# A GNN layer kernel: row gathers issued up to twelve groups ahead instead of four, with another wait ahead of the first

## What was changed

The first gather waits for the transposed source indices instead of the last copy of p rows, and from then on a group's gathers wait for the group twelve before it, the depth of the ring, not four.

```diff
-AHEAD = 4
 LATE = 2
@@ gpsimd
             pool.wait_ge(q_st, 16 * (HX // GT))
-            pool.wait_ge(p_ev, HX // GT)
+            pool.wait_ge(tr_copied, 1)
 
 
             for g in range(G):
-                if g >= AHEAD:
-                    pool.wait_ge(m1_done, g - AHEAD + 1)
+                if g >= RING:
+                    pool.wait_ge(m1_done, g - RING + 1)
                 for j in range(GT):
                     t = GT * g + j
                     pool.indirect_dma_start(qg[:, g % RING, j, :], None, q_tab[:, :], IOA(ap=src_ti[:, t:t + 1], axis=0)).then_inc(q_ld[g % RING], 16)
```

## The computation

```python
h = x @ W1 + b1
h_i = h[dst]
h_j = h[src]
e = jnp.concatenate([h_i, h_j - h_i], axis=-1)
m = jax.nn.relu(e @ W2 + b2)
m = jax.nn.relu(m @ W3 + b3)
out = jax.ops.segment_max(m, dst, num_segments=N_NODES)
x = _layernorm(x + jax.nn.relu(out), axis=-1)
# second layer: segment_sum(edge_weight[:, None] * x[src], dst) @ W.T + b, then the same residual and norm
```

## Where the time went without the edit

| | us |
|---|---|
| median of 3 runs | 2605.1 (2599.45 to 2607.84) |
| profiled execution, own time | 2607.84 |
| its span | 2606.1 |
| PE busy | 1951.5 (75%) |
| DVE busy | 1618.1 (62%) |
| POOL busy | 1278.6 (49%) |
| ACT busy | 817.4 (31%) |

### Its profile

One profiled execution on the slowest core, in us unless ns is written; L12 is line 12 of the kernel. 1 busy time (PEld: TensorE's weight loads), 2 busy tenths in 40 slices (PEclk: granted clock), 3 DMA queues, 4 the chain that ended last, 5 costly groups with the idle time before them and its releaser, 6 DMA issues.

```text
span 2606.1 us, 62039 instructions
## 1 busy us (share of the span) xinstructions
PE 1951.5 (75%) x15568; PEld 1707.5 (66%) x15568; DVE 1618.1 (62%) x4450; ACT 817.4 (31%) x2385; POOL 1278.6 (49%) x1300
## 2 busy tenths in 40 slices
PE   4657777777777777777774478888788887788884
PEld 4645565555555556555553478778788887788884
DVE  3546666676676766666669454444444444688887
ACT  0422333333232333323331244554445454000003
POOL 6246566666666666666655245555555555100000
PEclk7879899999999999999896699999999999899997
DMA  4245555555555555555552256666666666788885
GB/s 116 79 117 149 139 150 147 150 149 148 148 150 152 146 150 147 149 152 147 151 144 61 68 187 211 207 215 210 202 212 208 213 210 210 238 268 266 261 266 175
DMA packets 534341, 447.34 MB, mean 172 GB/s; under 512 B 64731, under 2 KB 499383, under 8 KB 534240
## 3 DMA queue, kind: packets, MB, share of 16 engines
q1 hardware_dynamic: 342788, 208.10, 29.1%
q0 software_dynamic: 53312, 138.17, 16.8%
q10 hardware_dynamic: 138140, 100.06, 12.8%
HBM read 300.43 MB, written 145.64 MB: 171 GB/s over the span
## 4 chain that ended last, share of the span: by engine, by line
PE 45%; issue 19%; DVE 9%; another core or an unknown queue 9%; SPq 9%; ACT 3%; DVEq 2%; DMA 1%; ACTq 1%; POOL 0%; POOLq 0%
SPq L495 6%; PE t_ps L1461 5%; PE z_ps L1461 5%; PE z_ps L1386 5%; PE t_ps L1395 4%; PE m_ps L1485 4%; PE m_ps L1373 4%; PE m_ps L1374 4%; PE z_ps L1485 3%; PE t_ps L1485 2%; DVE run L990 2%; DVEq L1182 1%; DVE whole L968 1%; SPq L491 1%
## 5 line engine op out<-in xcount | busy, mean ns | idle before, releaser
L424 POOL DMA_INDIRECT whole<-q_tab,src_ti x784 | 763.1, 973 | 504.5 <-remote 254.2
L441 POOL DMA_INDIRECT tab<-whole,row_at x392 | 407.5, 1039 | 364.1 <-ACT whole L699 193.9
L1120 DVE TENSOR_SCALAR whole<-row_bc,node_id 128x768 f32<-128x768 uint8 x392 | 231.3, 632 | 401.0 <-DMA row_bc<-rel_tab 145.1
L1461 PE MATMUL z_ps<-win,whole 128*128 128x128 f32 x2352 | 300.1, 285 | 72.4 <-issue 26.6
L1373 PE MATMUL m_ps<-ident,whole 128*128 128x128 f32 x1568 | 326.6, 292 | 33.5 <-issue 21.3
L636 ACT ACTIVATE m<-m_ps,bias 128x512 f32<-128x512 f32 x196 | 134.7, 687 | 681.8 <-remote 653.1
L1461 PE MATMUL t_ps<-win,whole 128*128 128x128 f32 x2352 | 302.6, 286 | 52.6 <-issue 33.9
L1461 PEld LDWEIGHTS z_ps<-win,whole 128*128 128x128 f32 x2352 | 280.7, 197 | 78.3 <-issue 46.0
L1461 PEld LDWEIGHTS t_ps<-win,whole 128*128 128x128 f32 x2352 | 282.8, 198 | 58.6 <-issue 37.7
L1374 PE MATMUL m_ps<-oh,win 128*128 128x128 f32 x1568 | 318.3, 286 | 1.4 <-issue 1.4
L1373 PEld LDWEIGHTS m_ps<-ident,whole 128*128 128x128 f32 x1568 | 260.0, 207 | 73.2 <-issue 73.0
(11 more groups left out here) (277 smaller groups left out, 3126.3 us busy)
## 6 DMA issues: line engine op xcount, KB each, us to landing
win<-p_tab SPq DMA_DIRECT2D x784, 64.0 KB
seg_tab<-run_e ACTq DMA_DIRECT2D x196, 256.0 KB
win<-xw_tab SPq DMA_DIRECT2D x784, 64.0 KB
whole<-tab SPq DMA_DIRECT2D x220, 200.0 KB
whole<-tab ACTq DMA_DIRECT2D x220, 200.0 KB
row_bc<-seg_row_tab SPq DMA_DIRECT2D x196, 128.0 KB
row_bc<-rel_tab SPq DMA_DIRECT2D x196, 96.0 KB
whole<-q_tab,src_ti POOLq DMA_INDIRECT x784
```

Of the source, the lines that this page charges most:

```text
L424: pool.indirect_dma_start(qg[:, g % RING, j, :], None, q_tab[:, :], IOA(ap=src_ti[:, t:t + 1], axis=0)).then_inc(q_ld[g % RING], 16)
L441: pool.indirect_dma_start(tab[:, :], IOA(ap=row_at[0:FR, k:k + 1], axis=0), fat[0:FR, k % RR, :], None).then_inc(fat_st[k % RR], 16)
L1120: last = V.tensor_scalar(pick[:, s, j, :], row_bc[:, r, 0:GK * SLOTS], node_id[:, j:j + 1], None, ALU.is_equal)
L1461: last = mm(fat_bank[s][0:FR, c, q * P:(q + 1) * P], lhsT=pick[:, s, j, (c * SL + q) * FR:(c * SL + q + 1) * FR], rhs=win[:, r % UN, CK * ...
```

## Timing with the edit

The edit cost 0.92% of the run time.

The changed kernel took 2626.2 us (median of 6 runs, 2616.1 to 2632.9), the kernel before 2602.3 us (2596.3 to 2607.8): ratio 1.0092, 95% interval 1.0064 to 1.0120. It is slower, by 24 us or 0.9%. The profiled execution has a span of 2631.6 us, 25.5 more than before.

The account below looks back on a forecast made before the run. The prediction took the ring of TensorE and ScalarE as the limit, unchanged by the change. Steady state 0, at most 2 or 3 us off at the start and +1 to +4 us summed to about 0: 2605 us, range 2590 to 2616.

Parts of the forecast that it names:

- The step that failed: Stage of the gathers, steady state: with a lead of twelve GpSimd runs ahead once, then waits as before; 0 us.
- The second step: Stage of the gathers, 6.2 us per group: TensorE and ScalarE waiting on each other are the limit, which the change leaves alone.
- The third step: Start, before the first ReLU: at most 2 or 3 us come off; gathers beside VectorE's counting and placing add 1 to 4.
- the sum of about 0: Whole kernel: steady state 0 us, at most 2 or 3 us off at the start, against +1 to +4 us on VectorE.
- The faster case: TensorE's 47.7 us idle ahead of L1373 are late gathers: 64 us could go, to about 2541 us; chance of faster 0.19.
- The strongest slower case: Early gathers on the path of VectorE, at the start, put at 2614 us; chance of slower 0.15.

## Review

### Why the prediction was wrong

**The main cause.** GpSimd issued 48 gathers in one unbroken series of 60 us, because a lead of twelve groups lets it, and beside such a series the other engines nearly stand still. Such a hold-up at the start, less what the last groups win, makes the 24 us (2626.2 us against 2602.3). With the early first gather this fell on the placing of the p rows, on which the first group waits: the first ReLU came at 218.7 us instead of 162.7. With the lead of twelve alone, the first gather at its old place, the kernel took 2629.7 us against 2600.3 (ratio 1.0111): its series was of 52 gathers, and the hold-up stood between the first and the second ReLU, 58 us apart instead of 15. With the early first gather and a lead of four it took 2602.3 us (ratio 1.0006). With the full change and pauses of about 2 us between the gathers of the first twelve groups the first ReLU came at 167.1 us and the time was 2605.6 us; two ReLUs 38 us apart came later, beside a series of 28 gathers that followed the pauses. So the hold-up at the start goes by the length of the series, and not by its place. Nor is it the amount of data: while the engines stood still the DMA engines moved 74 GB/s, and 149 in the middle of the stage; there, gathers of half the rows (125 GB/s) left a group at 6.3 us. That breaking up every series would bring a gain is not shown: with pauses ahead of every group no long hold-up was left, and the time was still 2623.7 us.

**The step that failed: GpSimd runs ahead once and then waits as before, which was put at 0 us.** That held for the steady state: 6.20 us per group before and 6.23 after. What it passed over is the running ahead itself. The prediction gave it no price; it is 60 us of gathers without a pause, in which the other engines hardly work (TensorE 3.1 us of work from 125 to 162 us, instead of 20.8). This is the term that was missed: +56 us ahead of the first group, less the 10 us that the kernel before loses in the same way in its own series of 20 gathers. The rows showed it beforehand: the first ReLU at 162.69 and the next at 177.66 us, 15 us for a group that later takes 6.2, with GpSimd issuing all the while until 174.44.

**The second step: the ring of TensorE and ScalarE is the limit of the steady state.** Wrong, though it cost the forecast nothing, as a deeper lead leaves the number of gathers alone. With three gathers per group instead of four (the fourth tile keeping older rows) the kernel before took 2371 us instead of 2602, 5.0 us per group instead of 6.2, with all the work of that ring left in. GpSimd's idle time of 1.4 us per group was read as room. It was not: the waits of ScalarE, VectorE and GpSimd end together, and only after GpSimd's four gathers are out, as the timeline of the kernel before shows in the middle of the stage:

```profile
807.28 0.39 PE L1374 MATMUL m_ps<-oh,win 128*128 128x128 f32 x2
...
807.96 0.94 POOL L424 DMA_INDIRECT whole<-q_tab,src_ti  x1 [0.30 <-issue]
810.06 0.36 DVE L917 TENSOR_TENSOR scratch<-s_ps,blk_oh 128x196 f32<-128x196 f32 x1 [2.03 <-remote]
810.11 0.69 ACT L636 ACTIVATE m<-m_ps,bias 128x512 f32<-128x512 f32 x1 [3.20 <-remote]
810.26 0.94 POOL L424 DMA_INDIRECT whole<-q_tab,src_ti  x1 [1.36 <-remote]
```

The fourth gather ends at 808.90 us; VectorE, ScalarE and GpSimd all go on within 0.2 us, 1.2 us later. The work of TensorE was not what was missing: its last matmul for this ReLU ends at 807.67 us, 2.4 us ahead of it. In the middle of the stage a ReLU comes 4.2 us after that matmul in the median, and 1.2 us after a gather's end. Once the gathers are out it follows at once, as for the last group:

```profile
1378.13 0.39 PE L1374 MATMUL m_ps<-oh,win 128*128 128x128 f32 x2
...
1378.55 0.69 ACT L636 ACTIVATE m<-m_ps,bias 128x512 f32<-128x512 f32 x1 [1.01 <-PE m_ps L1374]
```

**The third step: at the start at most 2 or 3 us come off, and gathers beside VectorE add 1 to 4 us.** That early gathers hold up others was named, but with the wrong size and the wrong carrier. It was priced from a gather of 2.64 us beside one VectorE operation, a wait of single instructions for each other. The hold-up has another form: VectorE's instructions kept their 0.35 us, and the time from one to the next grew to about 1.4 us; ScalarE sat idle for 21.1 us, and TensorE for 13.3 us ahead of a matmul at 145.2 us and 35 us ahead of the next at 181.3. The Trainium skill, "SBUF — State Buffer", section "Who interferes with whom", tells of a pair of SBUF ports that VectorE and GpSimd share, and says of such port conflicts that "PE and ACT never wait on anyone". By that rule the gaps of ScalarE (21.12 us) and of TensorE (2.43 us between single instructions) beside the gathers are not waits for those ports.

**The gain that was not seen.** Once the last gather is out, a group takes 4.1 us. With a lead of twelve, twelve groups and not four run so, which wins about 16 us. It is why the changed kernel lost 24 us and not 40. That the time moved by as little as 0.9% is therefore no merit of the sum of about 0, which had neither the loss in its size nor this gain.

**The faster case.** It had 64 us to win if TensorE's 47.7 us of idle time ahead of the gathered rows, between 400 and 1300 us, were late gathers. With a lead of twelve 40.1 us of it remain, so at most a small part was.

**The range.** 2590 to 2616 us held none of this. The strongest slower case was put at 2614 us, by early gathers on the path of VectorE; the measured 2626.2 us lies 12 us above it.

**What stays open** is by which path the gathers hold up the others. The traces show that TensorE and VectorE get single instructions out slowly where the code has no wait, and that one engine goes on late although the other's result is there: 35 us from TensorE's matmul to VectorE in the long series, 4.2 us from TensorE to the ReLU in the steady state. Four copies on ScalarE that each wait for the one before take their usual 1.48 us even then. A shortage in bringing instructions to the engines would fit the first. The Trainium skill, "Runtime: NRT & Kernel Launch", section "Instruction fetch mechanics", says that each engine fetches its instructions by DMA in blocks. No run here shows whether it is that. Nor is it known why two short fills ahead of every group (2623.7 us) cost as much as they freed; there the steady state took 6.33 instead of 6.20 us per group, at a granted clock of 0.87 instead of 0.95.

### What to carry to other kernels

Idle time of an engine off the critical path is not always free to fill: before a prefetch is made deeper, look in the trace at what the other engines do while that engine issues without a pause. Where they resume together, each time just after it stops, try whether it sets the pace, as here, where fewer operations on it helped (one gather less of four took 230 us off) and a deeper lead gathered the hold-up in one place. Look at how many such operations can follow each other, above all ahead of the first group.

### What the runs showed of the hardware

- A gather on GpSimd took 0.907 us in the median for 64 rows and 0.946 us for 128 rows of 512 bytes, so here its price goes by the operation far more than by its rows.
- Beside an unbroken series of gathers, one each 1.25 us, the other engines kept going for some 9 us (113.2 to 122 us in the changed kernel) and then slowed: in places to one instruction per 1.4 us on TensorE (205.4 to 209.6 us, with the lead of twelve alone) and on VectorE (131.7 to 134.6 us), elsewhere to none for over 20 us. They were back 5 to 8 us after the last gather of a series of 28 to 52 (230.9 after 225.8, 219.4 after 214.1, 181.0 after 172.9), 3 us after one of 20 (177.5 after 174.4), and 1.2 us after the four of a group. Inside a series there were also stretches of a few us in which they worked as usual, as VectorE at 202.6 to 204.6 us in the run with pauses in the first groups.
- In the steady state the ReLU came 4.2 us after TensorE's last matmul for it in the median, beside gathers; with the gathers over, 0.04 us after.
- In this stage a group took 6.2 us beside four gathers, 5.0 us beside three, and about 4.1 us beside none.
